# Loop heads placed at slot 0 of a fetch block, and a branch hint at the top of each trip, in a two-layer retention and mixture-of-experts kernel

## The chip, the cores and the metric

The kernel runs on one core of one Trainium2 chip. The metric is device time in microseconds (us) of one execution; several executions give a median. PE is TensorE, DVE is VectorE, ACT is ScalarE, POOL is GpSimd and SP is SyncE. Each of the five engines has a sequencer of its own, which reads that engine's instruction stream, keeps its registers, waits for semaphores and takes its branches; the engine proper does the arithmetic that the sequencer hands to it.

## The reference

The input is 16 sequences of 512 tokens of width 128 in float32. Four blocks follow each other, and each is followed by a residual addition and a layer norm:

```python
x = _layernorm(x + _L0_attn_ref(x, ...))   # retention, 4 heads, rotary q and k, decay mask, rms norm, silu gate
x = _layernorm(x + _L0_ffn_ref(x, ...))    # 8 experts, top 2, F = 256
x = _layernorm(x + _L1_attn_ref(x, ...))   # retention, 8 heads, decay mask, group norm, silu gate
x = _layernorm(x + _L1_ffn_ref(x, ...))    # 8 experts, top 2, F = 512
```

An expert is `silu(x @ gate) * (x @ up) @ down`; the two best experts of each token are mixed with softmax weights. All of it is computed in float32 accuracy.

## The kernel before, in words

The kernel has five stages. `retention0` and `retention1` work on one sequence in a step (16 steps, plus the lags of their software pipeline), and they also choose the experts and scatter the token rows by expert with indirect DMAs from POOL (L366). `experts(0)` and `experts(1)` work on 71 tiles of 256 rows in a step each: they gather a tile (SP, L932), transpose it (PE, L1086), split weights and activations into a high and a low part (ACT L969 and L972, DVE L1060 and L1064), multiply (PE, L1099 and L1109), and scatter the results by indirect DMA (POOL, L952). `finish` combines the two results of each token, normalises and stores. Between stages all engines meet, and a stage's semaphores are cleared.

In every stage each engine runs its own copy of the same step program. `run_steps` (L83) writes it: the first steps are unrolled in Python, so that their instructions stand one behind the other; then comes a loop in the engine's own instruction stream (L91), whose body holds 2 steps in the retention stages and 4 in the expert stages and in `finish`; then the last steps are unrolled again. Nothing but semaphores ties the loops of the five engines together: there is no barrier at the branch that closes a trip.

Trips of the loops: 5 in `retention0` (`first, last = 3, SEQS // 2`), 14 in `experts(0)` (3 to 17), 4 in `retention1` (4 to 8), 14 in `experts(1)` and 2 in `finish` (2 to 4), which makes 39 for ACT, DVE and POOL. PE has no part in `finish` and makes 37. SP starts its retention loops at 5 and makes 36. So there are 24 loops, and the branch back is taken 34 times on ACT, DVE and POOL, 33 times on PE. A loop of SP, POOL or ACT is short in the program. The longest bodies are those of DVE and PE: 320 instructions of DVE in `retention0` and 428 in `retention1`, and on PE some 550 in each of these two, since a matmul is a weight load and a multiplication.

What surrounds the branch at L91: an ALU_OP adds one to the loop register, a COMPARE_BRANCH goes back to the head, and a FUSED_REGOPS at the head prepares the counter from which the body's register values (wait counts, buffer addresses) are made. Ahead of the loop a MOVE sets the register, and the unrolled code runs straight into the head.

The instructions of each engine are read from memory in blocks, by transfers that the profile lists as queues of the kind "instruction".

Of the kernel before, what the change touches and what calls it, by code (L numbers as in the profile page):

```python
# [48 lines left out]
def turn(i, sub, lag, count, unroll):  # L49

    k = sub - lag
    if isinstance(i, int):
        n = unroll * i + k
        return Turn(n, n // 2, n % 2, n // 4, n % 4) if 0 <= n < count else None
    if unroll == 4:
        return Turn(i * 4 + k, i * 2 + k // 2, k % 2, i + k // 4, k % 4)
    return Turn(i * 2 + k, i + k // 2, k % 2)
# [25 lines left out]
def run_steps(eng, first, last, count, lags, body, between=(), unroll=2):  # L83


    total = count + max(lags)
    for s in range(unroll * first):
        body([turn(s // unroll, s % unroll, lag, count, unroll) for lag in lags])
        if s < len(between):
            between[s]()  # L90
    with eng.Fori(first, last) as i:  # L91
        for sub in range(unroll):
            body([turn(i, sub, lag, count, unroll) for lag in lags])
    for s in range(unroll * last, total):
        body([turn(s // unroll, s % unroll, lag, count, unroll) for lag in lags])

def build(nc, x, w_proj, wo, gnorm, rope, router0, gate0, up0, down0,
# [9 lines left out]
    with whole:  # L107
# [319 lines left out]
        def retention0():  # L427
            ph = ExitStack()
            with ph:
# [72 lines left out]
                def _(sp):  # L502
# [8 lines left out]
                    def body(ts):  # L511
# [15 lines left out]
                        if isinstance(ts[0].n, int) and 2 <= ts[0].n < 2 + E:  # L527
                            load_expert(sp, 0, ts[0].n - 2, s_wx0)

                    run_steps(sp, (2 + E) // 2, last, SEQS, [0], body)  # L530
                    tiles.fill(sp)

                @block.gpsimd
                def _(pool):
                    nc.gpsimd.memset(c_half[:], -0.5).then_inc(s_cset, 1)
                    nc.gpsimd.memset(c_ones[:], 1.0).then_inc(s_cset, 1)
                    nc.gpsimd.memset(c_zero[:], 0).then_inc(s_cset, 1)
                    pool.wait_ge(s_cset, 3)
                    pool.wait_ge(s_const, n_const)

                    def body(ts):
                        _, b, c, d = ts
                        if c:
                            norm.power(pool, c)
                        if d:
                            router.put_places(pool, d)
                            router.scatter(pool, d)

                    run_steps(pool, first, last, SEQS, lags, body)
                    for i in range(2):  # L550
                        pool.wait_ge(router.sent[i], SCATTERS * SEQS // 2)

                @block.scalar
                def _(act):
# [62 lines left out]
                    act.wait_ge(s_wp, 16)  # L617
                    nc.scalar.copy(w_hi[:], w_raw[:]).then_inc(w_hi_there, 1)
                    run_steps(act, first, last, SEQS, lags, body)

                @block.vector
# [1095 lines left out]
```

## Time and profile before

| what | value |
|---|---|
| three runs | 1494.30, 1493.58, 1500.45 us; median 1494.3 us |
| the profiled execution | 1492.25 us |
| its span, first to last instruction | 1490.4 us |
| what lies around the span | 1.85 us |
| mean granted TensorE clock | 0.92 |

The profile comes from one execution of its own. Its span is what the rows below divide; the 1.85 us around it belong to the execution, not to any row. Times of rows count from the start of the span. "Busy" counts the engine proper: register operations, branches and semaphore waits are the sequencer's, and the views mark them with a q behind the engine (DVEq); those of TensorE stand under PEldq. In a timeline row, what stands in brackets is how long the engine was idle ahead of the instruction, and what ended that.

### The profile page before, as it was taken

How to read it: one execution, taken by the hardware profiler on the slowest of the kernel's cores; microseconds unless marked ns; L12 is line 12 of the kernel's file. 1: busy time of each engine (PE TensorE's matmuls, PEld its weight loads, DVE VectorE, ACT ScalarE, POOL GpSimd, SP SyncE). 2: the span in 40 equal slices, each digit the busy share in tenths (PEclk: the TensorE clock that was granted, in tenths of full speed). 3: DMA queues.
4: the chain of work that ended last, by engine and by line, in shares of the span. 5: the costliest groups of instructions: out<-in, count | busy, mean ns of one | idle time of the engine just before them, and what ended most of it. 6: DMA issues, size and time to landing. Idle time of an engine off the chain costs nothing. (4 is left out here: it accounts for less than half of the span.)

```text
span 1490.4 us, 32441 instructions
## 1 busy us (share of the span) xinstructions
PE 1256.0 (84%) x9090; PEld 1097.0 (74%) x9091; DVE 1031.3 (69%) x3441; ACT 783.7 (53%) x1548; POOL 688.6 (46%) x929
## 2 busy tenths in 40 slices
PE   2999999998199999289999999995499999999900
PEld 1888888886099999157776776774499999999900
DVE  1688889887366666147888888876466666666458
ACT  1455455453166666155655555652355555555456
POOL 0025544455548887400445353455244444444556
PEclk7999999998599999679999999996699999999955
DMA  7112111200223332321212111101211111111055
GB/s 206 45 37 65 50 37 37 64 28 30 69 77 99 100 98 92 117 70 37 92 59 75 37 51 67 33 26 32 76 55 55 53 55 53 55 55 53 33 191 155
DMA packets 81382, 101.27 MB, mean 68 GB/s; under 512 B 15138, under 2 KB 59554, under 8 KB 80866
## 3 DMA queue, kind: packets, MB, share of 16 engines
q1 hardware_dynamic: 53714, 59.72, 13.9%
q0 software_dynamic: 17280, 35.56, 6.6%
q10 hardware_dynamic: 10320, 5.19, 1.2%
q8 instruction: 31, 0.51, 0.1%
q14 instruction: 37, 0.30, 0.1%
HBM read 60.69 MB, written 43.94 MB: 70 GB/s over the span
## 5 line engine op out<-in xcount | busy, mean ns | idle before, releaser
L952 POOL DMA_INDIRECT expert_out<-e_ysb,e_idx x284 | 283.0, 996 | 90.9 <-issue 78.2
L1099 PE MATMUL bank<-e_x_hi,e_w_hi 128*128 128x256 f32 x852 | 255.3, 300 | 0.5 <-DVE e_h L1070 0.4
L1099 PE MATMUL bank<-e_x_lo,e_w_hi 128*128 128x256 f32 x852 | 242.7, 285 | 0.0
L1099 PE MATMUL bank<-e_x_hi,e_w_lo 128*128 128x256 f32 x852 | 242.6, 285 | 0.0
L1109 PE MATMUL bank<-w_dn,e_h 128*128 x1704 | 212.9, 275 | 2.4 <-ACT e_ysb L986 2.4
L1070 DVE TENSOR_TENSOR e_h<-bank,e_sgl 128x512 f32<-128x512 f32 x213 | 146.3, 688 | 95.0 <-PE bank L1099 94.8
L1109 PEld LDWEIGHTS bank<-w_dn,e_h 128*128 128x128 f32 x1704 | 202.6, 192 | 2.6 <-issue 2.6
L978 ACT ACTIVATE e_sgl<-bank 128x512 f32<-128x512 f32 x213 | 127.3, 598 | 120.9 <-PE bank L1099 110.7
L1099 PEld LDWEIGHTS bank<-e_x_hi,e_w_hi 128*128 128x128 f32 x852 | 164.4, 193 | 4.8 <-issue 1.5
L1099 PEld LDWEIGHTS bank<-e_x_lo,e_w_hi 128*128 128x128 f32 x852 | 164.9, 194 | 0.0
L1099 PEld LDWEIGHTS bank<-e_x_hi,e_w_lo 128*128 128x128 f32 x852 | 164.6, 193 | 0.0
L1060 DVE TENSOR_TENSOR e_w_lo<-w_gu,e_w_hi 128x512 fp32r<-128x512 f32 (+1 forms) x142 | 136.7, 963 | 24.2 <-ACT e_w_hi L969 20.4
L366 POOL DMA_INDIRECT scattered<-a_r_x,a_r_idx x128 | 130.1, 1016 | 43.9 <-issue 43.9
L366 POOL DMA_INDIRECT scattered<-b_r_x,b_r_idx x128 | 125.9, 983 | 43.8 <-issue 43.8
L1448 PE MATMUL bank<-b_qx,b_kT 128*128 128x512 f32 x256 | 124.2, 608 | 2.8 <-ACT b_qx L1326 2.3
L969 ACT CAST e_w_hi<-w_gu 128x512 fp32r (+1 forms) x142 | 118.4, 834 | 11.5 <-issue 9.0
L1468 PEld LDWEIGHTS bank<-b_v,b_sT 128*128 128x128 f32 x1024 | 119.5, 192 | 0.0
L1468 PE MATMUL bank<-b_v,b_sT 128*128 128x16 f32 x1024 | 118.8, 258 | 0.0
L948 POOL TENSOR_TENSOR e_idx<-e_at,c_zero 128x2 uint32<-128x2 uint32 x142 | 29.3, 206 | 173.6 <-ACT e_ysb L986 135.8
L231 POOL TENSOR_TENSOR a_n_rstd<-a_n_ve,c_half 128x4 f32<-128x4 f32 x16 | 21.7, 1359 | 189.1 <-DVE a_n_ve L226 189.1
L1326 ACT ACTIVATE b_qx<-b_qr,b_m_head 128x512 f32<-128x512 f32 x128 | 80.2, 708 | 48.3 <-DVE b_qr L1403 48.3
L1086 PE MATMUL bank<-c_ident,e_xg 128*128 128x128 f32 x284 | 56.3, 281 | 48.9 <-DMA e_xg<-scattered 48.2
(261 smaller groups left out, 2676.9 us busy)
## 6 DMA issues: line engine op xcount, KB each, us to landing
e_xg<-scattered SPq DMA_DIRECT2D x142, 129.0 KB, 2.1
b_cy<-expert_out SPq DMA_DIRECT2D x32, 256.0 KB, 2.8
f_cy<-expert_out SPq DMA_DIRECT2D x32, 256.0 KB, 2.8
expert_out<-e_ysb,e_idx POOLq DMA_INDIRECT x284, 2.2
a_xb<-in_x SPq DMA_DIRECT2D x16, 256.0 KB, 2.8
out<-f_x ACTq DMA_DIRECT2D x16, 256.0 KB, 2.3
scattered<-in_spare SPq DMA_DIRECT2D x2, 1032.0 KB, 7.5
scattered<-in_spare SPq DMA_DIRECT2D x16, 129.0 KB, 3.1
```

What stands on the lines that cost most here:

```text
L366: nc.gpsimd.indirect_dma_start(out=scattered[0:E * REGION, :], out_offset=bass.IndirectOffsetOnAxis(ap=self.idx[t.odd][:, j:j + 1], axis=0 ...
L952: nc.gpsimd.indirect_dma_start(out=expert_out, out_offset=bass.IndirectOffsetOnAxis(ap=idx[d.slot][:, i:i + 1], axis=0), in_=ysb[d.slot][: ...
L969: nc.scalar.copy(w_hi[b.slot][:], w_gu[:, bass.ds(e, 1), :, 0:F].rearrange("p o g f -> p (o g) f")).then_inc(w_hi_there, 1)
L978: nc.scalar.activation(sgl[bank_of(j, c)][:], GB[bank_of(j, c)][:].rearrange("p (k n) -> p k n", k=2), ACT.Silu).then_inc(sg_there, 1)
L1060: nc.vector.tensor_tensor(w_lo[b.slot][:], w_gu[:, bass.ds(e, 1), :, 0:F].rearrange("p o g f -> p (o g) f"), w_hi[b.slot][:].bitcast(F32), ...
L1070: nc.vector.tensor_tensor(h[c.slot][:, 2 * j:2 * j + 2, :], UB[bank_of(j, c)][:].rearrange("p (k n) -> p k n", k=2), sgl[bank_of(j, c)][:] ...
L1086: mm = nc.tensor.transpose(TP[b.odd][:, i * P:(i + 1) * P], xg[b.slot][:, i, 0:D], c_ident[:])
L1099: mm = nc.tensor.matmul(banks[bank_of(j, c)][:, i * ROWS:(i + 1) * ROWS], w_[c.slot][:, g, f:f + P], x_[c.slot][:], start=(k == 0), stop=( ...
L1109: mm = nc.tensor.matmul(YB[d.odd][:, i * D:(i + 1) * D], h[d.slot][:, f, i * P:(i + 1) * P], w_dn[:, bass.ds(e, 1), f, :].rearrange("p o d ...
L1326: li = nc.scalar.activation(qx[a.odd][:, :, hd, :], qr[a.odd][:].rearrange("p (c t) -> p c t", c=CH), ACT.Copy, scale=m_head[:, hd:hd + 1])
L1448: nc.tensor.matmul(bank[:], kT[b.odd][:, c * P:(c + 1) * P], qx[b.odd][:, c, 4 * j:4 * j + 4, :].rearrange("p h t -> p (h t)"), start=True ...
L1468: mm = nc.tensor.matmul(O[:, at + hd * DH1:at + (hd + 1) * DH1], sT[c % 2][:, hd, :], v[b.odd][:, c, hd * DH1:(hd + 1) * DH1], start=(c == ...
```

## The change

Only the line that opens the loop in `run_steps` differs, so that it applies to all 24 loops:

```diff
--- before.py
+++ after.py
@@ -88,7 +88,7 @@
         body([turn(s // unroll, s % unroll, lag, count, unroll) for lag in lags])
         if s < len(between):
             between[s]()
-    with eng.Fori(first, last) as i:
+    with eng.bass.Fori(first, last, engines=(eng.engine,), hint_back_edge=True, head_slot={eng.engine: 0}) as i:
         for sub in range(unroll):
             body([turn(i, sub, lag, count, unroll) for lag in lags])
     for s in range(unroll * last, total):
```

`eng.Fori(first, last)` calls the same `Fori` of the library for its one engine, without the two options. [...] The body's instructions, their order, their semaphores and the tiles are untouched.

## Rows read from the trace of the kernel before

**Rows 1.** The page, part 1: busy time of each engine, share of the span, instructions.

```profile
PE 1256.0 (84%) x9090; PEld 1097.0 (74%) x9091; DVE 1031.3 (69%) x3441; ACT 783.7 (53%) x1548; POOL 688.6 (46%) x929
```

**Rows 2.** Windows by stage: length, busy us of each engine, clock, DMA share, GB/s.

```profile
764.00:996.00 232.00, 223.46 (x1430) 166.12 (x1428) 193.54 (x844) 135.09 (x260) 104.80 (x144) 1.00 0.15 48
...
1110.00:1390.00 280.00, 280.00 (x2413) 280.00 (x2412) 179.03 (x288) 163.30 (x288) 127.02 (x172) 1.00 0.17 54
```

**Rows 3.** Instructions of L91, ns min/median/max, first and last start.

```profile
L91 DVEq FUSED_REGOPS  x39: 62/85/92, 133.8 to 1463.1; - x39
...
L91 DVEq COMPARE_BRANCH  x39: 50/56/72, 175.6 to 1477.2; - x39
...
L91 PEldq COMPARE_BRANCH  x37: 76/208/231, 172.0 to 1374.1; - x37
```

**Rows 4.** L91 from 856 to 906 us: VectorE's branches in retention1.

```profile
L91 DVEq COMPARE_BRANCH  x2: 56/56/56, 857.3 to 905.2; - x2
```

**Rows 5.** DVE behind the first of these branches, by the timeline; idle time in brackets.

```profile
857.77 0.69 DVE L1362 TENSOR_TENSOR b_sT<-bank,c_causal 128x512 f32<-128x512 f32 x1 [0.37 <-issue]
```

**Rows 6.** The page, part 3: instruction queues: packets, MB, share of 16 engines.

```profile
q8 instruction: 31, 0.51, 0.1%
q14 instruction: 37, 0.30, 0.1%
```

**Rows 7.** DMA queues from 130 to 172 us, retention0's first trip.

```profile
q8 instruction: 2, 0.03, 0.4%
q14 instruction: 3, 0.02, 0.2%
```

**Rows 8.** All DMA queues from 176 to 338 us, retention0's later trips.

```profile
q0 software_dynamic: 2048, 4.23, 8.1%
q1 hardware_dynamic: 3203, 2.62, 5.4%
```

**Rows 9.** All DMA queues from 860 to 948 us, in retention1's loop.

```profile
q1 hardware_dynamic: 912, 2.63, 9.0%
q0 software_dynamic: 1024, 2.12, 7.3%
```

**Rows 10.** One POOL instruction of each step, retention1, by the timeline.

```profile
876.48 1.05 POOL L231 TENSOR_TENSOR b_n_rstd<-b_n_ve,c_half 128x4 f32<-128x4 f32 x1 [7.65 <-DVE b_n_ve L226]
...
900.39 1.04 POOL L231 TENSOR_TENSOR b_n_rstd<-b_n_ve,c_half 128x4 f32<-128x4 f32 x1 [7.48 <-DVE b_n_ve L226]
...
924.35 1.04 POOL L231 TENSOR_TENSOR b_n_rstd<-b_n_ve,c_half 128x4 f32<-128x4 f32 x1 [7.64 <-DVE b_n_ve L226]
```

**Rows 11.** One ACT instruction of each step, experts(1), by the timeline.

```profile
1151.95 0.38 ACT L972 CAST e_x_hi<-bank 128x256 fp32r<-128x256 f32 x1 [0.89 <-PE bank L1086]
...
1156.83 0.38 ACT L972 CAST e_x_hi<-bank 128x256 fp32r<-128x256 f32 x1 [0.89 <-PE bank L1086]
...
1161.71 0.37 ACT L972 CAST e_x_hi<-bank 128x256 fp32r<-128x256 f32 x1 [0.55 <-PE bank L1086]
```

**Rows 12.** L91 from 509 to 512 us: GpSimd's branch in experts(0).

```profile
L91 POOLq COMPARE_BRANCH  x1: 53/53/53, 510.1 to 510.1; - x1
```

**Rows 13.** POOL over one step and a bit, experts(0), by the timeline.

```profile
509.40 0.97 POOL L952 DMA_INDIRECT expert_out<-e_ysb,e_idx  x1 [0.30 <-issue]
510.38 0.21 POOL L948 TENSOR_TENSOR e_idx<-e_at,c_zero 128x2 uint32<-128x2 uint32 x1
...
513.02 0.21 POOL L948 TENSOR_TENSOR e_idx<-e_at,c_zero 128x2 uint32<-128x2 uint32 x1
```

**Rows 14.** The chain that ended last, at the branch of ACT in finish: start, us, what.

```profile
1464.26 0.05 ACTq L91
1464.32 0.20 issue
1464.51 0.06 ACTq L91
```

**Rows 15.** The page, part 6: the commonest DMA: KB each, us from issue to landing.

```profile
e_xg<-scattered SPq DMA_DIRECT2D x142, 129.0 KB, 2.1
```

## The prediction, made before the changed kernel was run

> **What bounds the kernel now.** I read the busy shares first, then the windows of single stages, and then everything that the trace has at L91, the line of the loop. TensorE is the engine with most work [rows 1]. In the loop of experts(1) it has no idle time at all, while VectorE, ScalarE and GpSimd are well below full [rows 2]. In retention1's loop TensorE is busy for 223 of 232 us and VectorE for 194, so the two hand work to and fro, and each may hold the other up. Only `finish` is bound by ScalarE.
>
> The change touches nothing but the 39 places where a trip begins and the 24 places where a loop is entered or left. So the question is what a branch back costs today, and who pays it. The branch itself is short: 56 ns on VectorE and 208 ns on TensorE (its minimum, 76, belongs to trips that end the loop) [rows 3]. What matters more is what comes behind it. If the head of the loop had to be read from memory again, its first instruction would come late by a transfer. The worst place that I found is VectorE in retention1: a branch at 857.3 [rows 4], and 0.37 us without work before its next instruction at 857.77 [rows 5]. This is the longest of the loop bodies on that engine, and nothing near a transfer's time hides there.
>
> The DMA queues say the same in another way. Over the whole span there are 31 instruction packets of 16 KB on one queue and 37 of 8 KB on the other (0.51 MB / 31, 0.30 MB / 37) [rows 6]. In retention0's first trip, 5 of them fall [rows 7]. In its later trips, over 162 us, there is none: the two data queues are all that the view lists [rows 8], and so it is in retention1's loop [rows 9]. Code that runs again is not fetched again, though the bodies of VectorE are 320 and 428 instructions long and those of TensorE some 550. Both options of the change treat an illness of which these rows show no sign.
>
> **What a branch back costs today, stage by stage.** In retention1 one instruction of each step stands at 876.48, 900.39 and 924.35 [rows 10]. The step without a branch takes 23.91 us, the one with the branches 23.96. So the branches of all engines together cost 0.05 us on the path. In experts(1) the steps take 4.88 us each, and the one across the branch (1156.83 to 1161.71) is no longer than the one before it [rows 11]: TensorE's queue of issued matmuls covers its 208 ns. In experts(0), GpSimd sets the pace: it does one indirect DMA behind another, 2.64 us to a step, and its branch at 510.1 [rows 12] falls under the DMA that runs until 510.37, so that L948 follows it at once at 510.38, just as it does in the next step at 513.02 [rows 13]. In `finish`, the single branch that is taken lies on the chain that ended last: 0.05, then 0.20 without work, then 0.06 us, 0.31 in all [rows 14]. The sum is 4 x 0.05 (retention0, put at retention1's price) + 3 x 0.05 + 0.31 = 0.66 us. That is all that a free branch could give back.
>
> **The parts of the change.** *The alignment of the head.* It can save a fetch only where one happens; the later trips have none [rows 8, 9], so its gain is 0. It adds one taken branch at each of the 24 entries, over at most 255 empty slots. The five engines enter at about the same step, and one of them at most is on the path, which makes five entries to pay for. Price of each: from nothing (where a queue covers it [rows 11]) to 0.37 us, the longest idle time behind a branch [rows 5]. I take 0.2, the stall behind the branch where it is bare [rows 14]: 5 x 0.2 = 1.0 us, bounds 0 and 1.9. The empty slots must be skipped or fetched; a few more packets at a DMA load of 15 to 17% [rows 2] I cost at nothing, since each comes while the unrolled code ahead runs.
>
> *The hint.* One more sequencer instruction in each trip and engine. The trace has none of its kind. The nearest are the register operations at the same place, up to 85 ns on VectorE [rows 3]; above I bound it by the 208 ns of TensorE's taken branch, and below by a gain of what a branch costs now. In experts(1) (14 trips) it is covered by TensorE's queue: nothing. In experts(0) (14 trips) GpSimd's sequencer has to be ready when the DMA ends; it has about a quarter of a microsecond from branch to 510.37, and I can't see how much of that is slack. Bounds 0 and 14 x 0.085 = 1.2 us; I take 0.3, since the branch itself costs nothing there [rows 13]. In the retention stages (9 trips) at most 0.085 us each shows, as VectorE stands bare there [rows 5]: 0.4 with half of it exposed. In `finish` 2 x 0.085 = 0.2. If GpSimd's or TensorE's cover were gone, all 39 trips at 0.085 would be 3.3 us, and at 0.208 it would be 8.1.
>
> *A cheaper branch.* If the hint makes the target ready sooner, some of the 0.66 us comes back. I take 0.1 of it.
>
> Together: 1.0 + 0.3 + 0.4 + 0.2 - 0.1 = +1.8 us. Against the profiled execution, 1492.25 us (span 1490.4 and 1.85 around it), this gives 1494.05. That execution is 2.05 us below the median of the runs, 1494.3, so the forecast for the median is 1496.1, rounded to 1496. No wait is added, and no DMA of the kernel is moved past another; what would be late next is only the instruction behind the head of each body.
>
> **The rivals.** *A fetch is put on the path (slower).* The unrolled code runs into the head today in plain sequence. The change makes a jump of up to 255 slots there, while the smaller packets hold 8 KB and the larger 16 KB [rows 6]: a jump may pass a whole small block and land in one that was not asked for. In the last trip the hint says "taken" for a branch that is not taken, which may cost the block behind the loop, ready today. The price of a miss is not in this trace; the nearest whole transfer is 2.1 us from issue to landing [rows 15]. One exposed miss for each of the five stages is 10.5 us: 1496 + 10.5 = 1506.5; one at entry and one at exit, 1517. It decides from the fourth exposed miss on (7.5 / 2.1). For it: both jumps are new. Against it: TensorE's queue and the semaphores' lags, two steps of 4.88 us in experts(1), can swallow 2.1 us on any other engine, and instruction blocks come ahead of use today.
>
> *Fetches are on the path today (faster).* The mechanism would be that VectorE's body in retention1 and retention0 reaches over more blocks than are kept, and that a head at slot 0 makes it reach over one less. With 2.1 us for each of the 7 branches back that VectorE takes there, it would give 14.7 us: 1496 - 14.7 = 1481.3. Against it stand 0.37 us of idle time instead of 2.1 [rows 5] and windows without an instruction packet [rows 8, 9]. [...]
>
> *The change does nothing.* The slots could be laid out alike, or the hint be ignored: 1494.3.
>
> **How the numbers follow.** The forecast has a chance of 0.62, no effect at all 0.19, the fetch put on the path 0.14 and the fetch taken off it 0.05. A measurement of this kernel can tell about 0.5% from no change, 7.5 us. The first two cases are both within that: same 0.81, slower 0.14, faster 0.05. The range starts at 1491.5: no effect, less the 0.66 us, and with a median that falls by some 2 us, as far as the profiled execution lies below the median. Above, bounds of 1.9 for the entries and 3.3 for the hints on 1494.3 give 1499.5; with the first steps towards the slower rival, one or two misses shown, it is 1503.
>
> **What would show it right or wrong.** At L91 a further kind of instruction should appear, 39 times on ACT, DVE and POOL. Steps of 4.88 us in experts(1), 2.64 in experts(0) and 23.9 in retention1 should stay within 0.1 us. The two windows within the loops [rows 8, 9] should still hold no instruction packet, and the total of instruction packets should grow by a handful. The slower rival would show as an idle time of 1 to 3 us, with "issue" as its end, right behind an entry or exit. The faster one would need VectorE's idle time behind its branch, 0.37 us, to shrink by more than it has. I am wrong if any stage as a whole moves by more than 2 us.

## The result and the profile after

The changed kernel takes 1514.41 us (median of 10 runs, 1508.63 to 1516.75), the kernel before 1496.16 (10 runs). The ratio is 1.0107, with a 95% interval from 1.0081 to 1.0134: slower, by 16 us by the ratio and by 18 us by the medians. The profiled execution has a span of 1512.9 us against 1490.4. The forecast of 1496 and its range up to 1503 were wrong; the time lies where the first rival put it, between its 1506.5 and its 1517.

Where do 22.5 us of span come from? The profiled execution of the kernel before was a fast one, 1492.25 us against a median of 1496.16, so not all of them can be the change's. I cut both traces where TensorE's sequencer enters and leaves its loops (its first and last row of L91 in each stage). The columns are lengths in us, the later ones those of the experiments below: A alignment alone, J a second jump at each entry, S the slots exchanged, H VectorE held by work. Column B is a second profile of the very program of before (it comes from an experiment whose edit had no effect), so before and B together show what differs without any change.

| stretch | before | B | after | A | J | S | H |
|---|---|---|---|---|---|---|---|
| start to retention0's loop | 130.1 | 131.2 | 132.3 | 132.2 | 131.3 | 132.0 | 131.9 |
| retention0's loop | 208.2 | 208.2 | 212.3 | 209.7 | 217.3 | 209.5 | 211.7 |
| to experts(0)'s loop | 94.2 | 93.4 | 94.6 | 92.3 | 95.5 | 96.4 | 94.8 |
| experts(0)'s loop | 148.3 | 148.7 | 151.0 | 150.8 | 150.4 | 148.9 | 147.2 |
| to retention1's loop | 175.8 | 177.9 | 179.3 | 178.5 | 178.8 | 177.5 | 176.3 |
| retention1's loop | 191.2 | 191.2 | 199.0 | 199.2 | 201.6 | 191.5 | 197.8 |
| to experts(1)'s loop | 152.9 | 154.3 | 153.2 | 152.8 | 154.6 | 152.7 | 153.4 |
| experts(1)'s loop | 273.4 | 273.4 | 273.4 | 273.4 | 277.4 | 273.9 | 273.0 |
| rest | 116.3 | 116.2 | 117.8 | 117.6 | 123.5 | 119.2 | 117.6 |

The stretches outside the loops differ by up to 2 us between two profiles of one program, and by up to 4 among all columns but J. In the first of them the clock that TensorE is granted from 20 to 40 us goes with it: 0.69 of full speed before, 0.51 after. So a single row of that kind proves little. The retention loops and experts(1)'s are steadier; experts(0)'s took 147.1 to 149.5 us in the traces in which GpSimd enters it on time. Three loops have grown: retention1's by 7.8 us, retention0's by 4.1, experts(0)'s by 2.7.

Now L91, the line of the change. The view lists the instructions of one line by engine and operation: count, duration in ns (min/median/max), first and last start.

```profile
L91 ACTq COMPARE_BRANCH  x44: 38/49/72, 134.8 to 1501.1; - x44
L91 DVEq COMPARE_BRANCH  x44: 51/61/92, 136.0 to 1499.7; - x44
...
L91 PEldq COMPARE_BRANCH  x41: 80/223/1091, 132.4 to 1395.1; - x41
...
L91 DVEq BRANCH_PREFETCH_HINT  x39: 39/39/68, 139.5 to 1485.5; - x39
L91 DVEq FUSED_REGOPS  x39: 63/85/92, 139.6 to 1485.6; - x39
```

The hint is there, 39 times at 39 ns, once in each trip, the last trip of each loop too. VectorE also has 44 branches in place of 39 [rows 3]: the five new ones are the jumps over the empty slots (13, 34, 47 and 231 slots at the last four of its entries, by the count further below). Look at the first of them, at 136.0: the next instruction of that sequencer, the hint, starts at 139.5. The same view between 774.4 and 779.8 us shows VectorE's entry into retention1's loop:

```profile
L91 DVEq MOVE  x1: 47/47/47, 774.4 to 774.4; - x1
L91 DVEq COMPARE_BRANCH  x1: 72/72/72, 774.5 to 774.5; - x1
L91 DVEq BRANCH_PREFETCH_HINT  x1: 39/39/39, 779.0 to 779.0; - x1
L91 DVEq FUSED_REGOPS  x1: 85/85/85, 779.1 to 779.1; - x1
```

A branch of 72 ns, and then 4.5 us in which the sequencer does nothing. The timeline of VectorE shows what that does to the engine:

```profile
774.42 0.17 DVE L343 CAST b_r_idx<-b_r_dst 128x8 uint32<-128x8 f32 x1
779.23 1.29 DVE L1362 TENSOR_TENSOR b_sT<-bank,c_causal 128x512 f32<-128x512 f32 x2 [4.63 <-issue]
```

4.63 us of idle time that end with "issue": no semaphore, no buffer, the instruction simply was not there. In the kernel before, the same TENSOR_TENSOR follows the same CAST after 0.04 us:

```profile
761.57 0.17 DVE L343 CAST b_r_idx<-b_r_dst 128x8 uint32<-128x8 f32 x1
761.78 1.29 DVE L1362 TENSOR_TENSOR b_sT<-bank,c_causal 128x512 f32<-128x512 f32 x2
```

I read all 24 entries in this way, from the MOVE ahead of the loop to the first FUSED_REGOPS of the body, in us. Before, each takes 0.06 to 0.12.

| entry (after) | retention0 | experts(0) | retention1 | experts(1) | finish |
|---|---|---|---|---|---|
| VectorE | 3.66 | 0.73 | 4.66 | 0.71 | 0.70 |
| ScalarE | 0.58 | 0.57 | 3.47 | 2.70 | 0.57 |
| GpSimd | 2.97 | 2.82 | 0.57 | 0.58 | 2.87 |
| SyncE | 3.23 | 0.65 | 4.41 | 0.66 | 3.53 |
| TensorE | 0.60 | 1.42 | 0.56 | 0.63 | - |

There are two kinds of entry: 14 of at most 1.42 us, of which 13 are below 0.75, and ten of 2.70 to 4.66. While VectorE waits, the queues of instruction packets move. This is the view of the DMA queues from 135 to 172 us of the kernel after, to be held against [rows 7], where it was 3 packets and 2:

```profile
q14 instruction: 7, 0.06, 0.7%
q8 instruction: 1, 0.02, 0.2%
```

Over the whole span there are 33 and 57 of them, against 31 and 37 [rows 6]. Within the loops, from 180 to 338 and from 872 to 968 us, the view still lists none, as before [rows 8, 9].

Do the late entries wait for these packets? SyncE's into retention0 can be read alone, since no other engine enters at that time. Its branch stands at 162.9, the hint behind it at 165.9. Between the two, from 162.9 to 166.0 us, the view of the queues lists

```profile
q14 instruction: 1, 0.01, 0.6%
```

and that packet starts at 164.4. By the packets' own times in the trace, all ten late entries have a packet of q14 that begins within the wait and ends 1.2 to 1.7 us before the first instruction of the loop. At SyncE's short entry into experts(1), from 1111.44 to 1112.10, the next such packet starts at 1112.58, when the loop has begun. So a late entry is a wait for a transfer of instructions, and a short one is not.

How does a wait of 4.66 us become 7.8? By the timeline of POOL, one instruction of each step, in the kernel before, with retention1's entry between the rows:

```profile
757.05 1.08 POOL L231 TENSOR_TENSOR b_n_rstd<-b_n_ve,c_half 128x4 f32<-128x4 f32 x1 [7.41 <-DVE b_n_ve L226]
...
780.75 1.04 POOL L231 TENSOR_TENSOR b_n_rstd<-b_n_ve,c_half 128x4 f32<-128x4 f32 x1 [7.34 <-DVE b_n_ve L226]
```

and in the kernel after:

```profile
769.91 1.08 POOL L231 TENSOR_TENSOR b_n_rstd<-b_n_ve,c_half 128x4 f32<-128x4 f32 x1 [7.41 <-DVE b_n_ve L226]
...
801.33 1.04 POOL L231 TENSOR_TENSOR b_n_rstd<-b_n_ve,c_half 128x4 f32<-128x4 f32 x1 [15.31 <-DVE b_n_ve L226]
...
825.24 1.05 POOL L231 TENSOR_TENSOR b_n_rstd<-b_n_ve,c_half 128x4 f32<-128x4 f32 x1 [7.50 <-DVE b_n_ve L226]
```

The step across the entry takes 31.42 us in place of 23.70, which is 7.72 more; the next takes 23.91, as it always did [rows 10]. The whole loss of the stage is in one step. The windows (length, busy us of each engine, clock, DMA share, GB/s) say what is in it beside the wait. First the kernel before, then the one after:

```profile
136.00:156.00 20.00, 19.41 (x135) 16.65 (x134) 17.77 (x68) 9.78 (x19) 9.49 (x13) 1.00 0.15 47
780.00:800.00 20.00, 19.08 (x112) 12.98 (x111) 16.38 (x74) 13.29 (x27) 10.72 (x15) 1.00 0.29 94
```

```profile
136.00:156.00 20.00, 18.11 (x89) 14.15 (x88) 13.28 (x48) 8.64 (x17) 8.40 (x12) 0.83 0.21 61
780.00:800.00 20.00, 20.00 (x104) 14.04 (x105) 13.56 (x52) 7.76 (x13) 4.79 (x5) 0.83 0.06 21
...
142.00:147.00 5.00, 5.00 (x18) 4.34 (x18) 2.77 (x12) 1.74 (x4) 3.78 (x5) 0.50 0.17 55
```

Behind each of the two late entries of VectorE, TensorE's granted clock is down from 1.00 to 0.83 over the 20 us, and in the piece from 142 to 147 us it is 0.50, the lower of the two levels that the traces show. Before it fell, TensorE had run short of work, since VectorE gave it none: from 774 to 780 us it was busy for 1.55 of 6 us (in the kernel before, from 761 to 766, for 4.51 of 5). In the kernel before, there is no such piece inside the loops.

### The profile page after: what moved, and what is told of

Same layout as the page of the kernel before. It is cut to its first block and busy times, and to the rows that moved or that the text cites. A ratio compares the mean times of both kernels' runs of the same rounds, so it can differ in the third digit from the quotient of the medians.

```text
span 1512.9 us, 32655 instructions
## 1 busy us (share of the span) xinstructions
PE 1267.4 (84%) x9090; PEld 1102.6 (73%) x9091; DVE 1029.9 (68%) x3441; ACT 783.7 (52%) x1548; POOL 687.9 (45%) x929
## 5 line engine op out<-in xcount | busy, mean ns | idle before, releaser
L952 POOL DMA_INDIRECT expert_out<-e_ysb,e_idx x284 | 284.5, 1002 | 92.3 <-issue 79.1
L948 POOL TENSOR_TENSOR e_idx<-e_at,c_zero 128x2 uint32<-128x2 uint32 x142 | 29.2, 206 | 175.8 <-ACT e_ysb L986 135.2
L1362 DVE TENSOR_TENSOR b_sT<-bank,c_causal 128x512 f32<-128x512 f32 x128 | 83.6, 685 | 24.4 <-PE bank L1448 16.9
```

Source lines behind the costliest of these rows:

```text
L952: nc.gpsimd.indirect_dma_start(out=expert_out, out_offset=bass.IndirectOffsetOnAxis(ap=idx[d.slot][:, i:i + 1], axis=0), in_=ysb[d.slot][: ...
L1362: nc.vector.tensor_tensor(sT[c % 2][:, 4 * j:4 * j + 4, :], bank[:].rearrange("p (h t) -> p h t", h=4), c_causal[:].unsqueeze(1).to_broadc ...
```

## The experiments

All of them edit the kernel before at or next to the same line, and are timed against it.

**Hint alone, and alignment alone.** The change taken apart:

```diff
+    with eng.bass.Fori(first, last, engines=(eng.engine,), hint_back_edge=True) as i:
```

> Only the hint, without the alignment. Theory A (the loss sits at the loop entries, where the jump over empty slots lands in a block that was not asked for): no jump, so the time is that of the kernel before, ratio 0.998 to 1.002, MOVE to hint under 0.1 us at every entry, and about 37 packets of 8 KB as before. In the changed kernel a trip of retention0 took 41.45 us against 41.57, so a gain of up to 1 us is possible. Theory B (the hint says taken in the last trip too, and costs the block behind the loop at each exit): ratio 1.004 or more, with idle times of 1 to 3 us behind the last branch of each loop.

```diff
+    with eng.bass.Fori(first, last, engines=(eng.engine,), head_slot={eng.engine: 0}) as i:
```

> Only the alignment at slot 0 of 256, without the hint. Theory A: the whole loss is here, ratio 1.008 to 1.013; from the entry branch to the next instruction of the sequencer it takes 2.6 to 4.5 us on VectorE in retention0 and retention1 and on ScalarE in retention1 and experts(1), and about 0.45 us where the empty slots are fewer than 128. Theory B: the exits cost nothing any more, ratio under 1.004.

Measured: the hint alone 1497.97 us, ratio 1.0018 (1.0006 to 1.0031); the alignment alone 1510.43, ratio 1.0112 (1.0091 to 1.0133), as much as the whole change. With the alignment alone the same ten entries are late as after the change, by 2.60 to 4.96 us; with the hint alone none takes over 1.3. So the loss is the alignment's. The hint alone costs between 1 and 5 us by its interval.

**A shorter jump.** Heads at a multiple of 128 slots, so that a jump passes over at most 127:

```diff
+    eng.addr_align(128, offset=0, max_nops=0)
     with eng.Fori(first, last) as i:
```

> [...] Theory A, with the distance as its cause: no entry of VectorE, ScalarE or SyncE takes over 1 us, ratio 0.999 to 1.003. Rival A2 (any jump at an entry costs a fetch, however short): 2.6 us or more at most entries, ratio 1.008 or more. GpSimd showed 2.7 us at two entries with fewer than 128 empty slots, so it may still show them.

Measured: 1495.64 us, ratio 1.0002 (0.9988 to 1.0016). The jump, now at L90, is taken at all 24 entries, and none is late. VectorE's into retention1's loop, by the views of L90 and L91 from 756 to 765 us:

```profile
L90 DVEq COMPARE_BRANCH  x1: 53/53/53, 761.9 to 761.9; - x1
```

```profile
L91 DVEq MOVE  x1: 36/36/36, 762.4 to 762.4; - x1
L91 DVEq FUSED_REGOPS  x1: 85/85/85, 762.5 to 762.5; - x1
```

The jump takes 0.5 us instead of 4.5, and 24 of them do not show in the time. There are 32 + 46 instruction packets, ten more than before: more packets alone cost nothing either.

**Both edits with the shorter jump**, the hint and the alignment to 128 together:

> Hint and alignment together, as in the change, but to 128 slots instead of 256. The distance theory says that this removes what the change loses: no entry of VectorE, ScalarE or SyncE over 1 us, ratio 1.000 to 1.003, the hint's own 1.0018 included. If hint and jump hurt each other, it is above 1.004.

Measured: 1496.71 us, ratio 1.0002 (0.9992 to 1.0012). A whole change of this form, without the long jumps, costs nothing that can be seen, the hint included.

**What the hint's slot costs**: an instruction that does nothing at the same place, without hint or alignment:

```diff
     with eng.Fori(first, last) as i:
+        eng.nop()
```

> No alignment and no hint, but a NOP at the head of each trip in the hint's place, so that all code stands in the same slots and as many instructions are issued as in the run with the hint alone (ratio 1.0018). If the hint's small loss comes from the extra instruction and the shifted slots, this gives 1.001 to 1.003 as well; if it comes from what the hint does (asking for a block, or a wrong guess in the last trip), this gives 0.999 to 1.0005.

Measured: 1495.47 us, ratio 0.9987 (0.9976 to 0.9999). In the trace it is a MOVE of 29 to 36 ns (median) at the head of every trip. One more instruction of the sequencer a trip isn't seen, and the small loss of the hint alone was not repeated with the shorter jump; I count the hint as nothing to 3 us.

**Two jumps at each entry.** The alignment twice:

```diff
+    eng.addr_align(256, offset=0, max_nops=0)
+    with eng.bass.Fori(first, last, engines=(eng.engine,), head_slot={eng.engine: 0}) as i:
```

> The suspected cost doubled: no hint; a jump to slot 0 of a block of 256, one MOVE there, and from it a second jump over nearly 255 empty slots to the next slot 0. Theory A: each of the 19 entries of the four engines other than TensorE takes a fetch, 2.6 to 4.5 us, and some take two; ratio 1.015 to 1.03, loop entries of experts(0), retention1 and finish all later. If the time is no more than in the changed kernel (1.011), the entries don't carry the loss.

Measured: 1531.13 us, ratio 1.0237 (1.0222 to 1.0252). The second jump starts right behind a multiple of 256 slots and goes to the next. All 24 second jumps are late, by 2.95 to 4.31 us, TensorE's too. The first jump is late as well at the ten entries of before and at TensorE's into experts(0) (3.42 us). In VectorE's entry into retention1 L90's branch stands at 777.8, the MOVE only at 782.1, and the body later still. There are 96 + 37 instruction packets. TensorE's own late jump can be seen in the branch itself (L91, 130 to 137 us):

```profile
L91 PEldq COMPARE_BRANCH  x1: 2869/2869/2869, 131.4 to 131.4; - x1
```

Column J has the price: now experts(1)'s loop too is 4.0 us longer: TensorE's own entry is late there, by 4.21 us.

**Who has to be late.** The alignment for VectorE alone, and for all but VectorE:

```diff
+    with eng.bass.Fori(first, last, engines=(eng.engine,), head_slot={eng.engine: 0} if eng.engine == mybir.EngineType.DVE else None) as i:
```

> Alignment to slot 0 of 256 for VectorE's five loops alone, no hint. With the alignment of all engines, VectorE waited 3.2 us at the entry of retention0 and 5.0 us at that of retention1, and TensorE followed it. Theory A1 (VectorE's two misses carry most of the loss, since TensorE waits for it there): ratio 1.005 to 1.008. Rival A3 (the loss is shared, or needs several engines to miss together): under 1.004.

> The same for the loops of the four other engines, VectorE's left as they were. A1: ratio 1.001 to 1.004, from ScalarE's 3.9 us at the entry of retention1 and the misses of ScalarE, GpSimd and SyncE in finish and experts, where TensorE's work covers most of it. A3: 1.005 or more. If this and the run of VectorE alone add up to the 1.011 of the full alignment, the costs are independent.

Measured: VectorE alone 1511.19 us, ratio 1.0086 (1.0068 to 1.0105), with two late entries, 3.66 and 3.97 us. The other four 1505.75, ratio 1.0051 (1.0034 to 1.0068), with late entries of 2.5 to 4.1; ScalarE's into retention1's loop, 3.40, makes the step across it 29.15 us in place of 23.70. The first was expected at 1.005 to 1.008, the second at 1.001 to 1.004 if slack hid it; both came out higher, the second clearly so: late entries of the other engines cost somewhat more than half as much, and are not hidden. The two ratios add up to 1.0137, against 1.0112 for the alignment of all. That may mean that engines which are late together share one delay, but the intervals are too wide to show it. In the profile of VectorE alone the clock fell again in later trips; between 826 and 980 us, in which two of these stretches lie, no instruction packet was moved:

```profile
805.00:811.00 6.00, 6.00 (x12) 2.90 (x12) 3.32 (x10) 0.91 (x2) 4.40 (x5) 0.50 0.14 45
812.00:850.00 38.00, 36.07 (x246) 27.83 (x245) 31.21 (x149) 21.66 (x42) 12.86 (x18) 1.00 0.12 37
856.00:862.00 6.00, 6.00 (x12) 3.14 (x12) 3.22 (x11) 1.14 (x3) 4.37 (x5) 0.50 0.14 45
```

The view is that of the windows. One step in two of this execution takes 27.3 us instead of 23.9. Of the six runs of this kernel the profiled one was the slowest (1518.0), so this is what can happen, not what does each time.

These steps show what the lower clock costs by itself, with no entry and no late instruction in them. Two neighbouring ones, from step mark to step mark of POOL:

```profile
821.20:845.10 23.90, 22.86 (x147) 16.89 (x146) 19.89 (x87) 13.88 (x28) 10.85 (x15) 1.00 0.13 44
845.20:872.40 27.20, 26.28 (x147) 18.51 (x146) 20.20 (x87) 13.88 (x28) 10.67 (x15) 0.87 0.12 39
```

TensorE does the same 147 matmuls, and is busy for 3.4 us more. The clock stands at 0.50 from 855.6 to 862.4, 6.8 us in which TensorE is never idle; half of that is the 3.4.

**Is it the length of the jump?** The traces tell how many empty slots a jump passes over. The change puts the heads at multiples of 256 slots; if an instruction takes one slot, the number is what the instructions from the head of one loop to the jump into the next lack to a multiple of 256. In the kernel after it gives 16 entries of the four engines other than TensorE, of whose records some can be missing; ahead of retention0 there is no head to count from. With 13 to 118 slots, nine entries take 0.57 to 0.73 us (VectorE 13, 34 and 47 slots; ScalarE 42 and 64; GpSimd 99 and 115; SyncE 112 and 118). With 135 to 246 slots, seven are late (GpSimd 135 slots, 2.82 us and 145, 2.87; SyncE 154, 4.41 and 182, 3.53; ScalarE 212, 3.47 and 246, 2.70; VectorE 231, 4.66). The expectations go by a count in the compiled programs, which is lower: its 215 and 192 slots of the alignment alone are 232 and 213 by that kernel's trace, and GpSimd's late jumps looked shorter than 128 by it. The test is to put the heads of the retention stages and of `finish` 128 slots off, which makes every jump longer or shorter by 128:

```diff
+    with eng.bass.Fori(first, last, engines=(eng.engine,), head_slot={eng.engine: 0 if count == STEPS else 128}) as i:
```

> No hint; the head at slot 0 in the expert stages and at slot 128 in the retention stages and finish. Distance theory (a jump over fewer than 128 empty slots lands in code that is there, about 0.5 us; one over more waits for a fetch, 2.6 to 4.5 us): against the kernel with all heads at slot 0, every retention loop's jump is longer or shorter by 128 slots, so hits and misses change places: VectorE's jump into retention1 (215 slots, 4.96 us) becomes short, 0.7 us or less, and so does ScalarE's (192 slots, 3.86 us), while ScalarE's into retention0 (0.5 us) becomes long, 2.6 us or more. retention1's loss should go, the ratio be 1.004 or less. Theory of the block start (slot 0 or the jump itself is what costs, at any distance): VectorE's and ScalarE's entries into retention1 still take 3.5 to 5 us, and the ratio is again 1.008 to 1.011.

Measured: 1501.38 us, ratio 1.0035 (1.0021 to 1.0049). The entries, with those of the alignment alone in brackets:

| entry | retention0 | experts(0) | retention1 | experts(1) | finish |
|---|---|---|---|---|---|
| VectorE | 0.64 (3.15) | 3.25 (0.62) | 0.61 (4.96) | 3.72 (0.59) | 3.11 (0.60) |
| ScalarE | 2.50 (0.50) | 3.09 (0.50) | 0.50 (3.86) | 0.48 (2.70) | 3.16 (0.49) |
| GpSimd | 0.54 (3.04) | 0.49 (2.60) | 2.56 (0.49) | 2.83 (0.50) | 0.49 (2.82) |
| SyncE | 0.56 (3.49) | 3.06 (0.54) | 0.52 (3.87) | 2.78 (0.54) | 0.53 (3.81) |

All 20 have changed sides, GpSimd's too. Ten are late as before, but others, and the loss is a third. Counted in this trace in the same way, 10 to 119 slots take 0.48 to 0.61 us (seven entries), 142 to 247 slots 2.56 to 3.72 (nine). With the 16 of the kernel after and the 16 of the alignment alone (14 to 119 slots short, 136 to 247 late), all 48 counted entries fit one border on the four engines, between 119 and 135 slots. VectorE's entry into retention1 in the timeline, to be held against the 4.63 above:

```profile
769.99 1.29 DVE L1362 TENSOR_TENSOR b_sT<-bank,c_causal 128x512 f32<-128x512 f32 x2 [0.59 <-issue]
```

retention1's loop is back at 191.5 us (column S). In experts(1), VectorE enters 3.72 us late and the loop grows by 0.5. In experts(0), VectorE, ScalarE and SyncE are late by over 3 us each, and the loop takes 148.9 us, as without them. A head at slot 0 is neither good nor bad; what counts is how the jump that leads there lies, and on which engine and in which stage it is late.

**Is it the fetch, or any delay at that place?** If any delay of that length costs as much, the ratio must come near the 1.0086 of VectorE alone. First 60 instructions that do nothing, on VectorE, ahead of its loops with 16 sequences:

```diff
+    for _ in range(60 if eng.engine == mybir.EngineType.DVE and count == SEQS else 0):
+        eng.nop(nofuse=True)
```

> No alignment, no hint and no jump: 60 instructions that do nothing hold VectorE's sequencer ahead of the loop in retention0 and in retention1 alone, some 2 to 4.5 us each. [...] Rival (the loss belongs to the new code layout or to the fetch's traffic, or is swallowed by the other engines' slack): ratio 1.002 or less, the clock stays at its upper level.

Measured: 1495.15 us, ratio 0.9988 (0.9966 to 1.0010). The trial failed in its means: the trace has no row for L89 or L90, and VectorE's entries take 0.07 to 0.08 us as before. The compiler had left the 60 instructions out: the compiled program is the same, byte for byte, as that of the kernel before. So nothing was held and the rival was not tested; what the run gives is a second profile of the kernel before, column B. Then the same with real work, a reduction of the mask `c_causal` into a tile of its own (`HOLD` names the two):

```diff
+    if eng.engine == mybir.EngineType.DVE and unroll == 2:
+        eng.bass.vector.tensor_reduce(HOLD[0][:], HOLD[1][:].unsqueeze(1).to_broadcast([P, 27, P]), mybir.AxisListType.X, ALU.add)
```

> The 60 instructions of the run before left no time in the trace, so that kernel held nothing. Here one reduction of 128x3456 elements into a tile of its own holds VectorE ahead of its loop in retention0 and in retention1, an estimated 3.6 us each from the 1.21 us of a reduction of 1024; no jump, no alignment, no hint, no change of the layout but one instruction. [...] Rival (the loss needs the fetch, not the delay: its traffic, or the code layout): the two holds are swallowed, ratio 1.002 or less, with TensorE at its upper level throughout.

Measured: 1505.74 us, ratio 1.0063 (1.0035 to 1.0090). The timeline of VectorE at retention1's entry, the same view of POOL's steps as above, and two windows:

```profile
766.82 0.17 DVE L343 CAST b_r_idx<-b_r_dst 128x8 uint32<-128x8 f32 x1
766.90 3.74 DVE L90 TENSOR_REDUCE hold<-c_causal 128x27 f32<-128x3456 f32 x1
770.56 1.28 DVE L1362 TENSOR_TENSOR b_sT<-bank,c_causal 128x512 f32<-128x512 f32 x2
```

```profile
762.31 1.08 POOL L231 TENSOR_TENSOR b_n_rstd<-b_n_ve,c_half 128x4 f32<-128x4 f32 x1 [7.40 <-DVE b_n_ve L226]
...
792.65 1.04 POOL L231 TENSOR_TENSOR b_n_rstd<-b_n_ve,c_half 128x4 f32<-128x4 f32 x1 [14.23 <-DVE b_n_ve L226]
```

```profile
771.50:774.50 3.00, 3.00 (x4) 1.31 (x5) 1.80 (x4) 0.00 (x0) 2.39 (x3) 0.50 0.19 58
778.50:781.50 3.00, 3.00 (x5) 1.03 (x4) 1.65 (x6) 0.54 (x2) 0.00 (x0) 0.50 0.08 25
783.00:950.00 167.00, 160.23 (x1015) 118.17 (x1014) 139.28 (x609) 97.60 (x189) 73.40 (x103) 1.00 0.17 54
```

No jump, no fetch of its own, and a layout that differs by one instruction: the step across the entry takes 30.34 us in place of 23.70, so 6.6 us for a hold of 3.74, and the clock is at 0.50 twice behind it. The rival falls. A late entry of VectorE costs here about what any delay of its length costs (1.0063 for two holds, 1.0086 for two late entries, with intervals that overlap), and in retention1 that is more than its length.

## Why the prediction was wrong

**The failed step is the price of the alignment**: each jump at an entry was priced "from nothing" to "0.37 us, the longest idle time behind a branch", which made 1.0 us for five entries, with bounds 0 and 1.9. Ten entries measured 2.70 to 4.66 us. The step took its price from the idle time behind branches *back*, whose target had been run before [rows 5, 14]. The jump at the entry goes *forward*, to code that has not run yet, and the rows of before hold no such jump. The text said so itself a few lines later ("The unrolled code runs into the head today in plain sequence"), but in the rival and not in the bounds of the term. With it fell "a few more packets ... I cost at nothing, since each comes while the unrolled code ahead runs": the packets do cost nothing where they come early (the heads at multiples of 128, ten more packets, ratio 1.0002), but for a long jump they come late.

**The rival had the mechanism**, at 2.1 us for a miss and at entry or exit. The price was too low: the DMA's own 2.1 us [rows 15] against 2.7 to 4.7 in the kernel after. How many slots a packet of 8 KB holds no run shows; what they show is a border between 119 and 135 slots. The place was half right. All late ones are entries. At the exits, from the last branch of a loop to the next instruction of its sequencer, VectorE, ScalarE, GpSimd and SyncE take what they took before to within 0.012 us (VectorE behind retention1 0.047 both times), and the hint alone costs next to nothing. That a queue or slack "can swallow 2.1 us on any other engine" holds in experts(1), where ScalarE enters 2.70 us late and the loop keeps its 273.4 us, and with the slots exchanged for three engines in experts(0) (148.9 us) and for GpSimd's 2.56 us in retention1 (191.5). It fails for ScalarE in retention1 (3.40 us late, the step 5.5 us longer), and in experts(0), bound by GpSimd, where the 2.82 us of GpSimd are paid nearly in full, +2.7; in the four traces in which GpSimd is late there, the loop takes 150.4 to 151.6 us.

**A term that neither case had** is the clock. In retention1, a wait of 4.66 us costs 7.7, and the same is shown without any fetch: 6.6 for 3.74. The granted clock says what the rest is: TensorE at 0.50 for a while after it starved. In the kernel after this is from 780.2 to 783.6 and from 787.0 to 790.4 us, 6.8 us in all, which is the length whose price stands above by itself, 3.4 us. So by an estimate from these rows, 4.66 + 3.4 = 8.1 for the step, of which 7.7 are seen; for the hold, with 6.8 us at the lower clock too, 3.74 + 3.4 = 7.1, of which 6.6 are seen. The wait and the clock together cover it, and some 0.5 us find slack. In retention0 the same entry is cheaper. VectorE's 3.66 us cost 4.1 in the kernel after, with 6.8 us at 0.50 from 141.9 on, but 2.1 where VectorE alone was aligned, late by the same 3.66, and the clock stayed at 1.00. So a starved TensorE does not always lose its clock; where it doesn't, this entry costs little more than half its length.

**The sum, redone from the runs**: retention1's entry 7.8, retention0's 4.1, experts(0)'s 2.7, which is 14.6 of the 16 to 18 us. The 3.5 us before retention1's loop are in large part not the change's: column B, the same program as before, has 2.1 of them, and the same dip of the granted clock (0.91 from 690 to 710 us there, 0.91 from 700 to 720 after, 1.00 before). The 2.2 us ahead of retention0 are of that kind too, with 1.1 in column B. `finish` stays open: +1.5 us after, but +2.9 in the hint's trace without a late entry. One part of the miss is small: over ten runs the kernel before has a median of 1496.16, while the forecast stood on 1494.3 from three.

**What was right**: the hint (0.9 us forecast; 1.0018 alone, 1.0002 with the shorter jump), no gain from branches back, since no instruction packet moves in the later trips (180 to 338 and 872 to 968 us of the kernel after), and the lengths of the steps away from the entries. In experts(1) ACT's instruction stands every 4.88 us, in experts(0) POOL's every 2.65, in retention1 POOL's every 23.9. The rows of the faster rival did not appear. Of the signs that were named, the packets grew by 22 and not by a handful, and the idle time with "issue" at an entry, the slower rival's sign, is there, though longer than its 1 to 3 us. The lengths of the bodies were counted as written, and were off: from one branch to the next the trace of before has 272 instructions of VectorE in retention1 and 210 in retention0, in place of 428 and 320, and 600 and 623 of TensorE, in place of some 550. For bodies of these lengths the windows show that nothing was fetched again [rows 8, 9]. The chance of 0.14 for the slower rival was too small: both its jumps were new, and nothing in the trace priced them.

## What to carry to other kernels

Aligning a loop's head puts a forward jump into a stream that ran straight. Price it as a fetch of 2.5 to 5 us per engine, not as a branch, and look at which engine pays it in which stage. If heads must be aligned, align them to the next multiple of 128 slots and not of 256 (none of 48 such entries was late here), and read for every engine the time from the last instruction ahead of the loop to the first inside it. A delay of the engine that feeds TensorE cost 1.7 to 1.8 times its length in retention1 (7.7 for 4.66 us, 6.6 for 3.74) and 0.5 to 1.1 times in retention0, depending on the clock, so test a one-off hold at its place, by a dummy instruction of its length that does real work, and see in the trace that it is there. And where the rows of before show no operation of the kind that is added, bounds taken from its nearest relative are not bounds.

## What the runs showed of the hardware that I had not expected

- A taken jump over 10 to 119 empty slots, counted in the traces, takes 0.4 to 0.75 us to the next instruction, one over 135 to 247 slots 2.5 to 5.1 us, on ACT, DVE, POOL and SP alike. On TensorE it was 0.4 to 1.5 us with one jump, 3.0 to 4.2 with a second, and once 3.4 at the first of two.
- Most packets on q14 are of 8 KB, those on q8 of 16 KB. Heads at multiples of 128 slots gave no late entry, heads at multiples of 256 gave ten.
- After 3.7 us without VectorE's work TensorE was granted 0.50 shortly afterwards, twice, in retention1; in one execution the drop came back in every second step of the loop, in stretches of 6.8 us that cost 3.4 us each. In retention0, with VectorE late by 3.66 us both times, it came in one kernel's profile and not in the other's.
